# Count multiplications of a two-layer GNN: two groups to a PSUM bank, 30 tiles a slot, twelve reload rooms

### What is the reference?

```python
h = relu(layernorm(x));  x = x + segment_sum(h[src] @ weight[etype], dst)      # layer 0, 16 relations
h = relu(layernorm(x))
agg = segment_sum(h[src], dst);  cnt = segment_sum(1, dst)                     # layer 1
out = (agg / max(cnt, 1)) @ W_l + b_l + h @ W_r
out = out + zeros_like(out).at[dst].set(edge_attr @ W_e + b_e)
x = x + out
```

### What was edited?

The schedule's units are now fills: one bank holds two groups side by side (columns 0 to 191 and 192 to 383), and the rule of two slots is applied to a fill. VectorE takes both groups of a fill in the slot after the fill's end, and waits for the second one to be done before it takes the first. `EACH` goes from 26 to 30. There are twelve rooms: the six new ones lie in the idx, last and rel entries of superblocks 36 to 71 and are used for loads from slot 360 on; a load takes the allowed room whose last use is oldest.

```diff
--- before.py
+++ after.py
@@ -125,18 +125,19 @@
     first_early = min(b for b in range(NT) if early[b])
     assert all(early[b] for b in range(first_early, NT)) and max(early) < NB
 
-    EACH, MOST_TILES, ROOM_TILES, STORE_SLOTS, LOAD_SLOTS = 26, 28, TB, 4, 3
-    ROOMS, ROOM_SB = 6, -(-ROOM_TILES * P // K)
+    EACH, MOST_TILES, ROOM_TILES, STORE_SLOTS, LOAD_SLOTS = 30, 28, TB, 4, 3
+    ROOMS, ROOM_SB = 12, -(-ROOM_TILES * P // K)
     HEAD, HEAD_WHOLE = 5, 3
     done = [0] * NT
-    mults = []
+    mults, fills = [], []
     mults_at = [[] for c in range(LAST)]
     early_mult = {}
     for c in range(LAST):
         left = EACH
         while left:
             if not mults or mults[-1]["at"] == mults[-1]["t1"]:
-                if len(mults) >= 2 and mults[-2]["end"] + 2 > c:
+                open_fill = fills and "end" not in fills[-1]
+                if not open_fill and len(fills) >= 2 and fills[-2]["end"] + 2 > c:
                     break
                 b = first_early + len(early_mult)
                 if b < NT and c > full_at[b]:
@@ -149,10 +150,16 @@
                            and c > mid_at[b // TB]["split"] and (b < first_early or b in early_mult)
                            and known - done[b] >= least]
                     if not can or not ROOM_SB * NG + LOAD_SLOTS <= c < SLOTS - AHEAD - 2:
+                        if open_fill:
+                            fills[-1]["end"] = c
                         break
                     b = max(can, key=lambda b: (min(known - done[b], MOST_TILES), -b))
                     mults.append({"b": b, "t0": done[b], "at": done[b], "t1": min(known, done[b] + MOST_TILES),
                                   "early": False})
+                if not open_fill:
+                    fills.append({"mults": []})
+                mults[-1].update(fill=len(fills) - 1, half=len(fills[-1]["mults"]))
+                fills[-1]["mults"].append(len(mults) - 1)
             m = mults[-1]
             n = min(left, m["t1"] - m["at"])
             mults_at[c].append((len(mults) - 1, m["at"], m["at"] + n))
@@ -161,8 +168,11 @@
             if m["at"] == m["t1"]:
                 m["end"] = c
                 done[m["b"]] = m["t1"]
+                if m["half"] == 1:
+                    fills[-1]["end"] = c
     for b, k in early_mult.items():
-        assert full_at[b] < mults[k]["end"] <= full_at[b] + 6 and mults[k]["end"] + 1 < mid_at[b // TB]["pend"]
+        assert full_at[b] < mults[k]["end"] <= full_at[b] + 6 and fills[mults[k]["fill"]]["end"] + 1 < mid_at[b // TB]["pend"]
+    assert all(fill["end"] + 1 < LAST for fill in fills)
     late_mults = [k for k, m in enumerate(mults) if not m["early"]]
     late_pieces = [(k, t) for k in late_mults for t in range(mults[k]["t0"], mults[k]["t1"], ROOM_TILES)]
     late_piece = {piece: i for i, piece in enumerate(late_pieces)}
@@ -172,6 +182,16 @@
             for t in range(t0, t1):
                 if (k, t) in late_piece:
                     late_load_at[c - LOAD_SLOTS].append(late_piece[k, t])
+
+    room_of, room_use, before_in, last_in = [], [], [], {}
+    load_slot = {i: c for c in range(SLOTS) for i in late_load_at[c]}
+    for i in range(len(late_pieces)):
+        able = [q for q in range(ROOMS) if load_slot[i] >= (q // 6 + 1) * ROOM_SB * NG]
+        q = min(able, key=lambda q: last_in.get(q, -1))
+        room_of.append(q)
+        before_in.append(last_in.get(q))
+        room_use.append(sum(r == q for r in room_of))
+        last_in[q] = i
 
     PIECE = NT // 2
     LATE = (NB - 1) * TB
@@ -300,7 +320,7 @@
         oh_lo, oh_hi = [v[:, 0:P] for v in wins], [v[:, P:P + HW] for v in wins]
 
         rooms = [work[:, i * S * K + h * ROOM_TILES * P // 2:i * S * K + (h + 1) * ROOM_TILES * P // 2].bitcast(BF16)
-                 .rearrange("p (t n) -> p t n", n=P) for h in range(2) for i in range(3)]
+                 .rearrange("p (t n) -> p t n", n=P) for h in range(ROOMS // 3) for i in range(3)]
         red2 = wrel_flat[:, P:2 * P].rearrange("p (b d) -> p b d", b=2)
         places = [work[:, i * PIECE * P // 2:(i + 1) * PIECE * P // 2].bitcast(BF16) for i in range(WORK_PLACES)]
         places += [cblk_f[:, h, i * PIECE * P:(i + 1) * PIECE * P] for h in range(2) for i in range(2)]
@@ -490,7 +510,8 @@
             return ps[:, q, :].rearrange("p (w c) -> p w c", w=WU)[:, :, 0:HW]
 
         def mult_bank(k):
-            return ps[:, 5 + k % 2, 0:3 * D]
+            at = mults[k]["half"] * 3 * D
+            return ps[:, 5 + mults[k]["fill"] % 2, at:at + 3 * D]
 
         def room_read(eng, i):
             k, t = late_pieces[i]
@@ -872,14 +893,16 @@
                 k, t0 = late_pieces[i]
                 b, t1 = mults[k]["b"], min(t0 + ROOM_TILES, mults[k]["t1"])
                 sp.wait_ge(cstored[b % 2], stores_of(b) + 16)
-                if i < ROOMS:
-                    sp.wait_ge(got[0][NG - 1], ROOM_SB * 16 * G)
-                    sp.wait_ge(LY[0]["attr_used"], ROOM_SB * NG + 1)
-                    sp.wait_ge(LY[0]["oh"], ROOM_SB * NG)
+                q = room_of[i]
+                if before_in[i] is None:
+                    used = (q // 6 + 1) * ROOM_SB
+                    sp.wait_ge(got[0][NG - 1], used * 16 * G)
+                    sp.wait_ge(LY[0]["attr_used"], used * NG + 1)
+                    sp.wait_ge(LY[0]["oh"], used * NG)
                 else:
-                    room_read(sp, i - ROOMS)
-                sp.dma_start(rooms[i % ROOMS][:, 0:t1 - t0, :].rearrange("p t n -> p (t n)"),
-                             counts_of(b, t0, t1)).then_inc(roomed[i % ROOMS], 16)
+                    room_read(sp, before_in[i])
+                sp.dma_start(rooms[q][:, 0:t1 - t0, :].rearrange("p t n -> p (t n)"),
+                             counts_of(b, t0, t1)).then_inc(roomed[q], 16)
 
             with sp.If(dense > 0):
                 for c in range(-NG, SLOTS):
@@ -1238,8 +1261,8 @@
                         pe.wait_ge(FB["ylow"], m["t1"] // TB)
                         if m["early"]:
                             pe.wait_ge(FU["out"], (b + 1) * UB)
-                        if k >= 2:
-                            pe.wait_ge(FE["parts"], k - 1)
+                        if m["fill"] >= 2 and m["half"] == 0:
+                            pe.wait_ge(FE["parts"], fills[m["fill"] - 2]["mults"][-1] + 1)
                     for t in range(ta, tb):
                         if m["early"]:
                             weights = cblk[:, b % 2, t, :]
@@ -1247,8 +1270,8 @@
                             q = (t - m["t0"]) % ROOM_TILES
                             i = late_piece[k, t - q]
                             if q == 0:
-                                pe.wait_ge(roomed[i % ROOMS], (i // ROOMS + 1) * 16)
-                            weights = rooms[i % ROOMS][:, q, :]
+                                pe.wait_ge(roomed[room_of[i]], room_use[i] * 16)
+                            weights = rooms[room_of[i]][:, q, :]
                         mm = pe.matmul(mult_bank(k), weights, y3d[:, t, :], start=(t == m["t0"]), stop=(t == m["t1"] - 1))
                         if t == m["t1"] - 1:
                             mm.then_inc(FE["done"], 1)
@@ -1687,7 +1710,7 @@
             def mult_result(k):
                 m = mults[k]
                 b = m["b"]
-                dve.wait_ge(FE["done"], k + 1)
+                dve.wait_ge(FE["done"], fills[m["fill"]]["mults"][-1] + 1)
                 three = mult_bank(k).rearrange("p (q d) -> p d q", q=3)
                 if m["early"]:
                     nc.vector.tensor_reduce(pend[:, b, :], three, AX, ALU.add).then_inc(FE["parts"], 1)
@@ -1737,9 +1760,10 @@
                                 make_keys((b + 1) // 2, u // 2)
                             if u == UB - 1 and b % 2 == 1 and b + 1 < NT:
                                 take_keys((b + 1) // 2)
-                    for k, m in enumerate(mults):
-                        if c == m["end"] + 1:
-                            mult_result(k)
+                    for fill in fills:
+                        if c == fill["end"] + 1:
+                            for k in fill["mults"]:
+                                mult_result(k)
                 bank_evicted(dve, "baseb", NB - 1)
                 dve.wait_ge(FB["ylow"], NB)
                 dve.wait_ge(FE["res"], len(late_mults))
```

### Where does the old version spend its time?

One profiled execution on the slowest core, in us unless ns is written; L12 is line 12 of the kernel. 1 busy time (PEld: TensorE's weight loads), 2 busy tenths in 40 slices (PEclk: granted clock), 3 DMA queues, 4 the chain that ended last, 5 costly groups with the idle time before them and its releaser, 6 DMA issues.

```text
span 4511.3 us, 82679 instructions
## 1 busy us (share of the span) xinstructions
PE 3021.0 (67%) x23397; PEld 2434.8 (54%) x23398; DVE 3458.2 (77%) x17440; ACT 2101.3 (47%) x6549; POOL 3147.1 (70%) x3230
## 2 busy tenths in 40 slices
PE   5835566555656666566666776767767777777799
PEld 2333444444444454454554555656656666666699
DVE  6546787787777887788887888888888888888823
ACT  3624554454554554445544555445454544545400
POOL 2277777777777777777777777777777777777700
PEclk9956676667767787787887888888989989988999
DMA  7724333333334243342343424423433333332289
GB/s 235 316 64 130 125 95 121 118 105 98 106 115 150 78 146 96 113 124 79 119 137 97 147 81 116 126 81 106 123 92 114 107 89 107 106 94 71 72 343 380
DMA packets 281567, 577.35 MB, mean 128 GB/s; under 512 B 92970, under 2 KB 192970, under 8 KB 269226
## 3 DMA queue, kind: packets, MB, share of 16 engines
q1 hardware_dynamic: 166350, 458.09, 28.4%
q0 software_dynamic: 101568, 105.81, 11.6%
q10 hardware_dynamic: 13200, 8.11, 0.8%
HBM read 335.74 MB, written 248.81 MB: 130 GB/s over the span
## 4 chain that ended last, share of the span: by engine, by line
POOL 56%; issue 18%; PE 12%; DMA 7%; DVE 3%; ACT 0%; POOLq 0%; SPq 0%; DVEq 0%; ACTq 0%
POOL msg L779 55%; DMA msg<-rel_table,arena 7%; PE ps L520 6%; PE ps L1268 4%; POOL wrel L770 1%; PE ps L1252 1%; PE ps L1157 1%; DVE batch L1559 0%; PE ps L1194 0%; DVE batch L1558 0%; DVE onehot L538 0%; DVE msg L1376 0%; DMA arena<-counts 0%; DVE arena L1558 0%; DVE arena L1559 0%
## 5 line engine op out<-in xcount | busy, mean ns | idle before, releaser
L779 POOL DMA_INDIRECT msg<-rel_table,arena x3125 | 3048.0, 975 | 953.7 <-issue 920.5
L987 ACT CAST arena<-ps 128x392 bf16<-128x392 f32 x3136 | 1328.5, 511 | 2012.1 <-PE ps L1194 1994.4
L520 PE MATMUL ps<-onehot,msg 128*81 128x128 f32 x6250 | 1083.1, 336 | 1124.7 <-DMA msg<-rel_table,arena 1069.5
L520 PEld LDWEIGHTS ps<-onehot,msg 128*81 128x81 f32 x6250 | 921.4, 191 | 1230.3 <-DMA msg<-rel_table,arena 1094.3
L1559 DVE TENSOR_SCALAR batch<-iota_h,wrel 128x196 bf16<-128x196 bf16 x4312 | 1243.4, 293 | 0.0
L1558 DVE TENSOR_SCALAR batch<-iota_h,wrel 128x128 bf16<-128x128 bf16 x4312 | 1166.8, 273 | 1.3 <-PE ps L1194 1.3
L538 DVE TENSOR_SCALAR onehot<-iota_w,arena 128x128 f32<-128x128 f32 x3125 | 685.6, 300 | 543.4 <-PE ps L520 541.9
L1194 PE MATMUL ps<-batch 128*128 128x196 bf16 x4312 | 762.4, 287 | 185.8 <-DVE batch L1559 91.8
L997 ACT ACTIVATE msg<-attr,arena 128x16 f32<-128x16 f32 x3125 | 680.0, 316 | 69.3 <-PE ps L520 56.3
L1252 PE MATMUL ps<-arena 128*128 128x192 bf16 x7238 | 687.4, 253 | 0.0
L1252 PEld LDWEIGHTS ps<-arena 128*128 128x128 bf16 x7238 | 634.6, 101 | 6.9 <-issue 0.5
(11 more groups left out here) (148 smaller groups left out, 1135.4 us busy)
## 6 DMA issues: line engine op xcount, KB each, us to landing
arena<-counts SPq DMA_DIRECT2D x458, 224.0 KB, 4.4
rel_table<-arena SPq DMA_DIRECT2D x98, 512.0 KB, 3.3
msg<-rel_table,arena POOLq DMA_INDIRECT x3125
counts<-arena SPq DMA_DIRECT2D x10, 3136.0 KB
arena<-counts SPq DMA_DIRECT2D x28, 896.0 KB, 12.3
attr<-in_edge_attr SPq DMA_DIRECT2D x125, 200.0 KB
counts<-arena SPq DMA_DIRECT2D x8, 2688.0 KB
arena<-counts SPq DMA_DIRECT2D x31, 672.0 KB, 10.8
```

What stands on the lines that cost most here:

```text
L520: mm = pe.matmul(ps[0:rows, bank, 0:WIN], msg[:, k, 0:rows], onehot[:, k, :], start=(k == 0), stop=(k == K - 1))
L779: pool.indirect_dma_start(msg[:, k, 0:D], None, table0, bass.IndirectOffsetOnAxis(ap=idx[:, c // NG, k:k + 1].bitcast(U32), axis=0)).then_ ...
L987: nc.scalar.copy(cblk[:, h, :, u * WU * WD:(u + 1) * WU * WD].rearrange("p t (w d) -> p w t d", d=WD), unit_cols(b, u).rearrange("p w (t d ...
```

### What were the times without the change?

| what | value |
|---|---|
| median of 3 runs | 4508.33 us |
| profiled execution, its own time | 4513.18 us |
| its span in the profile | 4511.3 us |
| granted TensorE clock, mean | 0.815 |
| TensorE (matmul) busy | 3021.0 us, 67% |
| VectorE busy | 3458.2 us, 77% |
| GpSimd busy | 3147.1 us, 70% |
| ScalarE busy | 2101.3 us, 47% |

### What was expected?

GpSimd's gathers bound the slots, then TensorE's leftover multiplications the end. 430 tiles x 83 ns take 36 us off, against a microsecond or two for smaller pieces: 4471 us predicted, between 4440 and 4503.

### What happened to the run time?

The edit saved 0.67% of the run time.

The changed kernel takes 4474.16 us (median of 6 runs, 4465.38 to 4488.49) against 4507.66 us (6 runs, 4499.26 to 4528.78). The ratio is 0.9933 with a 95% interval of 0.9914 to 0.9953: 30 us faster, between 21 and 39. The two medians differ by 33 us, as the ratio isn't their quotient.

What follows compares the result with a forecast made beforehand.

Steps and rivals of the forecast that it cites:

- Two bounds, one after the other: Whole kernel: GpSimd's 3,125 gathers set the path through 625 slots, about 6.3 us each; then TensorE's remaining 2,366 matmuls.
- How many tiles move: From the end into the slots: about 400 to 450 tiles, mostly into the last 60 slots.
- The product behind it: Last 60 slots: 27 or 28 tiles a slot where it was 21, so 6.5 x 60, about 400 to 450.
- at least 1,600 tiles would stay behind the slots: End: the last batch and nearly all of the one before come too late for any slot.
- The price of one: Multiplications after the last gather: 83 ns each once loads keep up, so 430 moved tiles take 36 us off.
- The microsecond or two that was forecast for smaller pieces: End after the last gather: smaller pieces cost that much in load latency and evictions.
- The slots take the tiles for nothing: Slots: seven more matmuls at about 92 ns add 0.65 us of TensorE work a slot, below the gathers' pace.
- the 85% forecast: TensorE's load in the slots: from about three quarters busy in the last slices to this share.
- The way to the other side: Last 270 slots grow 0.3 us each, loop loses 80 us, kernel takes 4552 us; slower by over 1%: 0.08.

### Why was the prediction right?

It was 4471 us, within 4440 to 4503; measured 4474.16, where the kernel before took 4507.66 in the same comparison, a ratio of 0.9933 (0.9914 to 0.9953). That the two agree within 3 us is partly luck, as single runs of the changed kernel lie up to 23 us apart. The main cause is that 455 of the 2,366 count multiplications behind the last gather moved into the slots, where GpSimd's gathers set the pace: from the last gather to the end it is 185.6 us instead of 222.1, 36.5 us or 80 ns for each tile. Point by point:

- **Two bounds, one after the other:** GpSimd's gathers through the slots, and TensorE's leftover multiplications (the tail) behind them. Right, and shown. With the slots of the kernel before and the changed kernel's tail of 1,911 matmuls, the kernel was 43 us faster (33 to 54; 33 by the medians); with the changed kernel's slots and the tail of 2,366 matmuls it was as fast as before (ratio 0.9997, 0.9977 to 1.0017).
- **How many tiles move.** 400 to 450 were forecast, 430 in the sum; 455 moved. The product behind it, 6.5 tiles a slot in 60 slots, is only 390, and their place was only partly right. By the schedule slots 560 to 619 rose from 1,311 to 1,647 tiles, 27 a slot as forecast, but that is 336 tiles; the other 119 come from elsewhere, 100 of them from slots 350 to 399. That 430 came near 455 is luck in part. The estimate had looked at the last 60 slots alone. That at least 1,600 tiles would stay behind the slots was right: 1,911 do.
- **The price of one.** 83 ns were forecast, from 58.50 us for 707 matmuls. 455 x 82.7 is 37.6 us, of which 36.5 arrive. The microsecond or two that was forecast for smaller pieces fits this, and TensorE's waits ahead of the tail's matmuls went from 10.0 to 13.9 us, but it is too small to be shown: four kernels with the same 1,911 matmuls behind the slots took 184.6 to 187.8 us there. The Trainium skill, "TensorE: Matmul & The Clock Gate", section "Back-to-back issue gap", gives N / 2.4 + 2.5 ns as the gap of an isolated warm matmul, by which an estimate for 192 columns is 82.5 ns. The same section says that a sustained stream of weight loads and matmuls departs from it and measures about 81 ns at 128 columns and 131 ns at 512. The 707 matmuls here are such a stream, and their 82.7 ns agree with the formula at 192 columns.
- **The slots take the tiles for nothing.** Right, with more room than was thought. In the stretch from 4000 to 4250 us TensorE is busy for 78% of the time, after 75%, and not for the 85% forecast. That sum had charged 92 ns for each of seven matmuls more a slot; in the profiles 240 tiles more, six a slot, took 15.8 us, 66 ns each, and the other matmuls took 8.5 us less (108.5 before, 100.1 after). The granted clock in the stretch was 0.94 after and 0.89 before. With half of the late tiles in the slots multiplied twice, 1,701 matmuls more, the kernel still had the ratio 0.9934, and TensorE was busy for 84% of that stretch at a clock of 0.98.
- **The way to the other side**, groups that wait for rooms or VectorE held up by the second group of a fill, so that the slots grow, didn't happen. With six rooms in place of twelve the ratio was 0.9938, and TensorE's multiplications in the slots had no idle time ahead of them. The time from the first gather to the last, less what gathers over 1.6 us took beyond the usual 0.95, was 4023.8 us after 4022.5.

The profiled pair differs by 48 us and the medians by 33. The difference is not the change's: the profiled run after had 26.0 us of gathers that took longer than usual, the one before 39.2. A kernel with the same slots as the changed one and the old tail had its last gather 21 us later, at 4299.3 us.

Pairing without the higher limit (two groups to a bank, 26 tiles a slot) was worth less than its tiles: 287 fewer behind the slots gave 14 us (7 to 21), and not the 23 that they are worth at 80 ns. The stretch behind the last gather was 19.5 us shorter, and 2.9 us of the rest are longer waits of TensorE there. What took the others is open: the time doesn't exclude a small cost of the pairing, though the loop of its profile shows none (4021.1 us without long gathers).

### What carries over to other kernels?

When one engine sets the pace of a long loop and another one's leftover work sets the end, count what the second leaves over, multiply it by its price behind the loop, and look for the rule in the schedule that keeps it out of the loop: here it was how soon a bank came free (287 tiles moved by that alone), more than how many tiles a slot may have (154). To see whether the loop takes the work for nothing, cross the halves (old loop with new end, new loop with old end), and add to the loop several times what was moved. Cut a profiled span at the last instruction of the engine that sets the pace before comparing two of them: the part behind agreed within 3.2 us for equal tails, while the part ahead moved by 20 us for equal slots.

### What did the runs show of the hardware?

- Of 3,174 gathers on GpSimd in a run, 18 to 28 take 1.6 to 9.3 us instead of 0.95, most at varying places, which adds 26 to 48 us in a run. They account for most of the spread between profiled loops here. In each of the eight profiles VectorE was busy for over 96% of the time of these gathers, on average, and for 80 or 81% of the time of the others. No run tests whether that is their cause, which is open. A 9.31 us one in the kernel before had almost no DMA traffic during it (a share of 0.02 from 858.5 to 867 us), while VectorE was busy for 8.09 of the 8.50 us; one of 5.43 us in the kernel with six rooms ran while a store of counts and a load of edge attributes were on their way.
- From 4000 to 4250 us TensorE's mean granted clock, which lies between the levels 1.2 GHz (0.5) and 2.4 GHz (1.0), was higher in the kernels with more work there, in a loop that kept its length: 0.89 before, 0.94 after, 0.98 with half of the late tiles doubled. In the same stretch 228 matmul records more took 7.3 us more of busy time, 32 ns each, and 515 more took 23.5 us, 46 ns each. That the work raised the clock is not shown, and it doesn't hold everywhere: from 3500 to 4000 us the clock was 0.91 before and 0.89 after, with 128 matmuls more.
